# Another order on ScalarE in pass 0, and the state's product in f32r from stacked parts

**Profile.** One profiled execution on the slowest core, in us unless ns is written; L12 is line 12 of the kernel. 1 busy time (PEld: TensorE's weight loads), 2 busy tenths in 40 slices (PEclk: granted clock), 3 DMA queues, 4 the chain that ended last, 5 costly groups with the idle time before them and its releaser, 6 DMA issues.

```text
span 503.3 us, 8449 instructions
## 1 busy us (share of the span) xinstructions
PE 488.1 (97%) x2346; PEld 396.7 (79%) x2362; DVE 377.6 (75%) x975; ACT 305.4 (61%) x567; POOL 321.5 (64%) x311
## 2 busy tenths in 40 slices
PE   8899897999999999999999999999999999999996
PEld 5776676888888887888888887888888888888884
DVE  6687675867778778968888777968888679856664
ACT  4766855556545676457665677457765665565553
POOL 6798787766556675567655675567555665656663
PEclk9999998999999999999999999999999999999999
DMA  8440000000000000000000000000000000000000
GB/s 285 123 132 27 8 20 0 1 1 1 0 1 1 1 2 2 1 1 0 0 0 0 0 0 0 0 0 0 0 0 0 22 1 1 0 23 21 1 1 21
DMA packets 9135, 8.77 MB, mean 17 GB/s; under 512 B 1795, under 2 KB 6932, under 8 KB 9108
## 3 DMA queue, kind: packets, MB, share of 16 engines
q1 hardware_dynamic: 8436, 7.99, 5.3%
q10 hardware_dynamic: 672, 0.46, 0.3%
HBM read 7.40 MB, written 1.05 MB: 17 GB/s over the span
## 4 chain that ended last, share of the span: by engine, by line
PE 85%; POOL 7%; issue 3%; DVE 2%; ACT 1%; DMA 1%; POOLq 0%; DVEq 0%; ACTq 0%
PE ps L1200 26%; PE ps L1206 24%; PE ps L1205 24%; POOL hid_lo L444 3%; PE ps L1034 2%; PE ps L1148 1%; POOL rot L403 1%; POOL rot L405 1%; PE ps L1204 1%; PE ps L1117 1%; PE ps L1202 1%; DMA w_qkv<-w_qkv_dram 1%; PE ps L1186 1%; PE ps L1185 1%; PE ps L1101 1%
## 5 line engine op out<-in xcount | busy, mean ns | idle before, releaser
L444 POOL TENSOR_TENSOR hid_lo<-hid_sb,hid_hi 128x512 fp32r<-128x512 f32 x199 | 257.2, 1293 | 165.3 <-ACT hid_hi L593 165.1
L618 ACT ACTIVATE silu_sb<-ps 128x512 f32<-128x512 f32 x175 | 104.1, 595 | 94.0 <-PE ps L1206 93.1
L973 DVE TENSOR_TENSOR act_sb<-ps,silu_sb 128x512 f32<-128x512 f32 x164 | 112.8, 688 | 62.9 <-PE ps L1206 30.3
L593 ACT ACTIVATE hid_hi<-hid_sb 128x512 fp32r<-128x512 f32 x200 | 125.4, 628 | 50.0 <-DVE hid_sb L954 42.1
L954 DVE TENSOR_TENSOR hid_sb<-ps,act_sb 128x512 f32<-128x512 f32 x166 | 113.5, 684 | 7.5 <-POOL hid_lo L444 2.9
L1200 PE MATMUL ps<-xh,gate_proj_hi 128*128 128x512 f32 (+1 forms) x200 | 86.3, 432 | 0.0
L1200 PE MATMUL ps<-xh,up_proj_hi 128*128 128x512 f32 (+1 forms) x200 | 81.4, 407 | 0.3 <-DVE z L973 0.3
L1200 PE MATMUL ps<-hid_hi,down_proj_hi 128*128 128x512 f32 x200 | 78.2, 391 | 0.2 <-POOL hid_lo L444 0.2
L1206 PE MATMUL ps<-xh,up_proj_lo 128*128 128x512 f32 (+1 forms) x200 | 78.1, 390 | 0.0
L1205 PE MATMUL ps<-xl,up_proj_hi 128*128 128x512 f32 (+1 forms) x200 | 78.0, 390 | 0.0
L1206 PE MATMUL ps<-xh,gate_proj_lo 128*128 128x512 f32 (+1 forms) x192 | 75.2, 392 | 0.0
(11 more groups left out here) (213 smaller groups left out, 579.9 us busy)
## 6 DMA issues: line engine op xcount, KB each, us to landing
stage<-gate_proj_dram SPq DMA_DIRECT2D x5, 320.0 KB, 3.8
stage<-up_proj_dram SPq DMA_DIRECT2D x5, 320.0 KB, 3.1
stage<-down_proj_dram SPq DMA_DIRECT2D x5, 320.0 KB, 4.5
out_dram<-xcur SPq DMA_DIRECT2D x4, 256.0 KB, 2.3
x_tok<-x_dram SPq DMA_DIRECT2D x3, 256.0 KB, 6.3
sin_t<-sin_dram SPq DMA_DIRECT2D x2, 256.0 KB, 4.9
x_tok<-x_dram ACTq DMA_DIRECT2D x1, 256.0 KB, 4.7
cos_t<-cos_dram SPq DMA_DIRECT2D x2, 128.0 KB, 4.3
```

Of the source, the lines that this page charges most:

```text
L444: nc.gpsimd.tensor_tensor(hid_lo[:, u % HBUF, :], hid_sb[:, u % 2, :], hid_hi[:, u % HBUF, :].bitcast(f32), ALU.subtract).then_inc(lo_read ...
L593: nc.scalar.activation(hid_hi[:, u % HBUF, :], hid_sb[:, u % 2, :], ACT.Copy).then_inc(hi_ready, 1)
L618: nc.scalar.activation(silu_sb[:, u % 2, :], bank(PS_G[u % 2]), ACT.Silu).then_inc(silu_ready, 1)
L973: nc.vector.tensor_tensor(dst, bank(PS_U[u % 2]), silu_sb[:, u % 2, :], ALU.mult).then_inc(told, 1)
```

**Starting point.**

| what | before |
|---|---|
| time of the profiled execution | 505.09 us |
| its span | 503.3 us |
| TensorE busy | 488.1 us (97%) |
| VectorE busy | 377.6 us (75%) |
| GpSimd busy | 321.5 us (64%) |
| ScalarE busy | 305.4 us (61%) |
| TensorE busy from 45 to 100 us of the span | 49.56 of 55 us, granted clock 0.97 |
| TensorE busy from 100 to 480 us | all of it, granted clock 1.00 |

**Task.**

```python
x = x + attention(layernorm(x))      # 16 heads of 8, rope on q and k, relu, linear attention
x = x + ffn(layernorm(x))            # router: 4 of 16 experts, 176 wide, plus 2 shared experts
x = x + recurrent(layernorm(x))      # see below
x = x + ffn(layernorm(x))            # the same weights again
# recurrent: combined = x @ W_in + b_in; embed, state_in = combined[:128], combined[128:]
#            gate = sigmoid(combined @ W_g + b_g)
#            state = gate * state + (1 - gate) * state_in      (8 wide, step by step)
#            out = concat(embed, states) @ W_out + b_out
```

**Modification.** In pass 0 ScalarE stores the rotated tile t-1 (`keep_rotated`) just ahead of the values of tile t, a half unit later than before; only the last tile keeps its place. The late routing comes first among ScalarE's side steps, and its normalized rows move from units 7 and 8 to 5.5 and 6. In the recurrence the state (8 rows and one of ones) is split into a high part (two ScalarE copies to f32r, unit 19) and a low part (two VectorE subtractions, unit 20), which stand in four bands of 32 partitions beside the parts of the weights; one f32r product takes the place of the f32 one. The mixing moves from unit 21 to 23, the sum behind it from 22 to 24. The state shares the memory of sin_t, and five copies of zeros on ScalarE clear the stacked tiles at the start.

```diff
-LATE, LATE_RANK, LATE_STATS, LATE_RSTD, LATE_SHIFT, LATE_Z = 2, 1, -1, 1, 7, 7
+LATE, LATE_RANK, LATE_STATS, LATE_RSTD, LATE_SHIFT, LATE_Z = 2, 1, -1, 1, 5, 5.5
-M_GATE, M_SIG, M_G, M_SCAN, M_MIX, M_X = 13, 14, 15, (17, 18), 21, 22
-F_FOLD, F_OUT = 17, 18
+M_GATE, M_SIG, M_G, M_SCAN, M_HIGH, M_LOW, M_MIX, M_X = 13, 14, 15, (17, 18), 19, 20, 23, 24
+F_CLEAR, F_FOLD, F_OUT = 2, 17, 18
...
-        stT = sb("stT", [P, BLK])
+        stT = sin_t[:, 0:BT].rearrange("p t a d -> p (t a d)")
+        st_parts = sb("st_parts", [P, BLK], f32r)
+        w_parts = sb("w_parts", [P, D], f32r)
...
+        def part(tile, n):
+
+            return tile[n * STACK:n * STACK + SD + 1, :]
...
+            def ones_row():
+                yield F_CLEAR
+                pool.wait_ge(rot_mul, 2 * NBLK * BT)
+                nc.gpsimd.memset(stT[0:SD + 1, :], 1.0).then_inc(padded, 1)
...
                 for t in range(BT):
                     yield A_QKV[a][t]
+                    if t:
+                        keep_rotated(a, t - 1)
                     take_values(a, t)
-                    yield A_QKV[a][t] + 0.5
-                    keep_rotated(a, t)
+                yield A_QKV[a][BT - 1] + 0.5
+                keep_rotated(a, BT - 1)
...
-                        yield (LATE_Z if late else R_Z + 1) + half
+                        yield LATE_Z + 0.5 * half if late else R_Z + 1 + half
...
+                yield M_HIGH
+                act.wait_ge(scan_step, SCAN_STEPS * (m + 1))
+                act.wait_ge(x_ready, NBLK + m)
+                for n in (0, 2):
+                    nc.scalar.activation(part(st_parts, n), stT[0:SD + 1, :], ACT.Copy).then_inc(st_high, 1)
...
+            act.wait_ge(padded, 1)
+            for t in range(BT):
+                nc.scalar.activation(st_parts[:, t * P:(t + 1) * P], w_mix_s[:, :], ACT.Copy).then_inc(parts_zero, 1)
+            nc.scalar.activation(w_parts[:, :], w_mix_s[:, :], ACT.Copy).then_inc(parts_zero, 1)
...
-            first_ffn([started(attention(2)), started(attention(3)), started(attend(2, B_LATE)), started(route(1, 1, late=True)),
+            first_ffn([started(route(1, 1, late=True)), started(attention(2)), started(attention(3)), started(attend(2, B_LATE)),
...
+                yield M_LOW
+                dve.wait_ge(st_high, 2 * (m + 1))
+                for n in (1, 3):
+                    nc.vector.tensor_tensor(part(st_parts, n), stT[0:SD + 1, :], part(st_parts, 0).bitcast(f32), ALU.subtract)\
+                        .then_inc(st_low, 1)
...
-                pe.wait_ge(scan_step, SCAN_STEPS * (m + 1))
+                pe.wait_ge(st_high, 2 * (m + 1))
+                pe.wait_ge(st_low, 2 * (m + 1))
                 for t in range(BT):
                     cols = slice(t * P, (t + 1) * P)
                     nc.tensor.matmul(ps[:, PS_A, cols], zT[:, cols], w_mix[:, :], start=True, stop=False)
-                    last = nc.tensor.matmul(ps[:, PS_A, cols], stT[:, cols], w_mix_s[:, :], start=False, stop=True)
+                    last = nc.tensor.matmul(ps[:, PS_A, cols], st_parts[:, cols], w_parts[:, :], start=False, stop=True)
```

More of the change, by code:

```diff
@@ L28 @@
 SMALL = GATE_AT + SD
+STACK = 32
 KVW = D + HEADS
@@ L256, in hybrid_kernel @@
         u_copied = sem("u_copied")
+        parts_zero, st_high, st_low = sem("parts_zero"), sem("st_high"), sem("st_low")
         block = ctx.enter_context(nc.Block())
@@ L266, in hybrid_kernel @@
                  "b_in_s": b_in_s, "w_g": w_g, "w_g_s": w_g_s, "b_small_in": b_small_in, "w_out": w_out, "w_out_s": w_out_s, "keep": keep}
-        LOGIT_STEPS, ROUTE_STEPS, CW_SPLITS, SCAN_STEPS, FOLDED, PADDED = 4, 35, 2 * PARTS - 1, 2, 5, 4
+        LOGIT_STEPS, ROUTE_STEPS, CW_SPLITS, SCAN_STEPS, FOLDED, PADDED = 4, 35, 2 * PARTS - 1, 2, 9, 3
         FFN_BLOCKS = 2 * NBLK
@@ L384, in _ @@
             nc.gpsimd.memset(ln_eps[:, :], LN_EPS).then_inc(pool_const, 1)
+            nc.gpsimd.memset(w_mix_s[:, :], 0.0).then_inc(padded, 1)
             nc.gpsimd.memset(cw_parts[:, :, :], 0.0)
-            nc.gpsimd.memset(stT[:, :], 0.0).then_inc(padded, 1)
-            nc.gpsimd.memset(w_mix_s[:, :], 0.0).then_inc(padded, 1)
             nc.gpsimd.memset(w_small[:, :], 0.0).then_inc(padded, 1)
             nc.gpsimd.memset(carry[:, :], 0.0).then_inc(carry_ready, 1)
-            pool.wait_ge(padded, 1)
-            nc.gpsimd.memset(stT[0:SD + 1, :], 1.0).then_inc(padded, 1)
             def rstd(ln, k):
@@ L468, in _ @@
             ffn(0, [started(route(1, late=True)), started(pieces(weight_lo, PIECE_LO_AT, SPLIT + 1)), started(attention(2)), started(attention(3))])
-            ffn(1, [started(route(2))])
+            ffn(1, [started(route(2)), started(ones_row())])
             with pool.Fori(2, LAST_REC + 1) as p:
@@ L601, in first_ffn @@
                         nc.scalar.activation(silu_sb[:, u % 2, :], bank(PS_G[u % 2]), ACT.Silu).then_inc(silu_ready, 1)
+                    if u == FIRST_C:
+                        beside([r0], UNITS)
                     beside(sides, u - 0.5)
@@ L605, in first_ffn @@
                         nc.scalar.activation(first_product(u), bank(PS_U[u % 2]), ACT.Copy).then_inc(u_copied, 1)
-                    if u == FIRST_C:
-                        beside([r0], UNITS)
                     for v in first_hids(u):
@@ L915, in fold @@
                 nc.vector.tensor_tensor(b_small[:, :], fold_bias, b_small_in[:, :], ALU.add).then_inc(folded, 1)
-                dve.wait_ge(folded, FOLDED - 1)
+                dve.wait_ge(parts_zero, BT + 1)
+                dve.wait_ge(folded, 2)
+                for n in (0, 1):
+                    nc.vector.tensor_copy(part(w_parts, n), w_mix_s[0:SD + 1, :]).then_inc(folded, 1)
+                dve.wait_ge(folded, 6)
+                for n in (2, 3):
+                    nc.vector.tensor_tensor(part(w_parts, n), w_mix_s[0:SD + 1, :], part(w_parts, 0).bitcast(f32), ALU.subtract)\
+                        .then_inc(folded, 1)
                 nc.vector.tensor_scalar(b_half[:, :], b_small[:, :], 0.5, None, ALU.mult).then_inc(folded, 1)
```

**Predicted.** The prediction took TensorE to bound the kernel, busy 488.1 of 503.3 us. From 504.67 it took off 4 (pass 0) and 1.2 (f32r product) and added 2.4 (new waits): about 501.9 us, range 498 to 505.5.

**Effect.** The kernel needs nearly the same time, 0.39% more.

The changed kernel took 506.06 us (median of 6 runs, 505.82 to 506.69) against 503.94 us for the kernel before on the same chip (6 runs, 503.02 to 505.32): ratio 1.0039, interval 1.002 to 1.0058. It is slower by 2.1 us (0.4%), where 2.8 us less were forecast, and it lies outside the range. The executions of the kernel before stand in two groups, at 503.0 to 503.4 and at 504.5 to 505.4 us, the upper at a lower mean granted clock (0.994 to 0.997 against 0.998 to 1.000 in the 18 made beside the experiments); its profile (505.09 us) is of one in the upper group, so a difference of the two traces shows some 1.4 us less than the medians do.

The account below looks back on a forecast made before the run.

Parts of the forecast that it names:

- TensorE is the limit, and only its gaps and the state's product can pay: Whole kernel: TensorE busy 488.1 of 503.3 us, so only its pass 0 gaps and the product with the state can pay.
- Pass 0 gives back about 4 us: Pass 0: storing the rotated tile later and earlier rows recover 4 us of 5.2 us waits and some 1.5 us slow clock.
- The f32r product saves 1.2 us: Mixing: 16 f32 products with the state cost TensorE 3.5 us; one f32r pass each was counted to save 1.2 us.
- New waits cost 0.6 us a block, 2.4 us in all: Mixing, four blocks: added copies and subtractions, with TensorE asking about 1.7 us sooner, bring 0.6 us of waits per block.
- Slower through three things at once: Strongest way to slower: f32r saves nothing, waits 1.5 us or more per block, pass 0 gives 2 us: 508 us; slower 0.13.

**Why the prediction was wrong.**

The measured outcome has one main cause. To split the state in two parts, ScalarE makes two copies (1.27 us) and VectorE two subtractions (1.40 us) in each of four passes, at a place where VectorE has hardly a gap; the mixing that used to hide such a delay now comes behind the products that are delayed. TensorE therefore stands still ahead of the up and the down product of unit 23, and a pass takes 58.48 us instead of 56.83. Four times 1.65 us is 6.6 us (6.0 us by the times below), more than pass 0 gained. With pass 0 changed and the mixing as it was, the kernel took 500.06 us and was faster than before by 0.75%; with all of the change it took 506.06 us.

- **TensorE is the limit, and only its gaps and the state's product can pay.** Right. In every run the time moved as the distance between marks on TensorE did.

- **Pass 0 gives back about 4 us.** Right in its mechanism, and near in size. With the rotated tile stored behind hid_hi (half a unit later, not one unit, as the prediction has it) the wait for the rotated tiles went from 3.9 to 1.8 us; with the rows earlier the wait for them (1.3 us) went away; and so did the 3.4 us at the lower granted clock (0.50) around the end of the long wait. The two edits of pass 0 were not run apart. The two traces show 5.3 us from the logits for pass 0 to those for pass 2, in a trace of before that has the slow clock; the times with this part alone show 3.3 us (500.06 against 503.32; 3.9 against the 503.94 of the main comparison). That VectorE is nearly full there, the reason given for getting back less, was misread: it was busy 11.90 of the 16 us from 64 to 80 us (74%). The copies of zeros at the start cost nothing that shows: the first logits come at 29.77 us, before at 30.31.

- **The f32r product saves 1.2 us.** A guess between two bounds (nothing, and three quarters of 3.5 us) that came out near: it saves 1.7 us. The mixing of a block takes 1.286 us instead of 1.702, 0.42 us less, four times. One product with `w_mix` and one with the state together take 0.335 us instead of 0.445, so the state's product of 128 columns fell from 0.22 to about 0.11 us, half and not a quarter. At 512 columns the trace of before shows nearly a quarter: the f32 gate product of the recurrence takes 0.86 us (from 193.41 to 194.50, less the 0.23 of the f32r product in between), an f32r product 0.23. The Trainium skill says in "FP8 and Floating Point Precision", section "TensorE Precision Notes", that true FP32 takes four passes through the array; if f32r is one such pass, which the section does not say, the state's product would by an estimate from that take 0.055 us here, and the measured half decides.

- **New waits cost 0.6 us a block, 2.4 us in all.** This is the step that failed. They cost 58.48 - (56.85 - 0.42) = 2.05 us a block, 8.2 us in all. The mechanism was in part the one that the prediction named: VectorE's work behind the router's splits, and a TensorE that asks 1.70 us sooner. Three things were missing in the size.
  - The first wait could have been bounded from the trace before. VectorE's product of unit 21 ended at 213.10 us, and TensorE began the up product of unit 23, which needs it, at 215.71; 1.70 us sooner is 214.01. Two subtractions at the prediction's own 0.6 us each put the end at 214.30, 0.3 us too late; at the measured 1.40 us it is 214.50, 0.5 us too late, before anything else is counted.
  - ScalarE's copies were listed in the prediction but not followed to VectorE. They stand ahead of the silu that VectorE's product of unit 20 needs: VectorE idles 0.71 us ahead of it, where before it did not idle. With VectorE's subtractions taken out and the copies kept, a pass still took 57.14 us; by this run 0.71 us of a pass are the copies' and 1.34 us the subtractions'. The copies were not taken out alone.
  - VectorE's second product of a unit (hid_sb), once delayed, delays hid_hi and hid_lo behind it and so the down product (0.46 us of idle time), and after a stall the next matmul starts 0.34 us later instead of 0.23. From start to start TensorE loses 1.07 and 0.11 us at the up product of unit 23, 0.63 and 0.11 at the down product behind it, and 0.04 and 0.11 at the down product one unit earlier: 2.07 us, which is the whole price.

- **Slower through three things at once: no gain by f32r, waits of 1.5 us a block, and only 2 us from pass 0, 508 us** (these terms add up to 508.7). The waits alone were enough: the other two did not happen.

- **Neither part of the mixing's change does it alone.** With the f32 product moved to unit 23 and no parts made, a pass took 56.84 us. With the parts made and thrown away, and the mixing left in unit 21, it took 57.28 us. Together they cost 2.05 us. With all of the change but the mixing one unit sooner, in 22, a pass took 57.16 us and the kernel 500.91 us: the mixing's 1.29 us then lie ahead of the late products and cover them, and what is listed is one wait of 0.41 us for the low part of the state. In no run did the f32r product pay for its parts: the f32 mixing with the new pass 0, at 500.06 us, was not beaten.

The passes, in us from one mixing to the next (all kernels but the first have the change in pass 0):

| kernel | distance |
|---|---|
| before | 56.83 |
| pass 0 changed, f32 mixing in 21 | 56.85 to 56.94 |
| the same, f32 mixing in 23 | 56.83 to 56.94 |
| parts made and not used, f32 mixing in 21 | 57.26 to 57.30 |
| f32r mixing in 23, copies but no subtractions | 57.12 to 57.15 |
| f32r mixing in 22, all of the change | 57.16 to 57.20 |
| f32r mixing in 23, all of the change | 58.47 to 58.48 |

**What to carry to other kernels.**

Work that is put beside a saturated engine has a price by place, not by the mean load of the engine that does it: follow the next thing that this engine owes the saturated one, add the new work in front of it, and compare it with the moment at which it is asked for. A stretch of other work on the saturated engine is a reserve for the rest; moved behind the products that it covered, it no longer helps them. Here the product that reads the new operand did better where it waited 0.4 us for it than one unit later, where it waited for nothing: the difference was 5.2 us.

**What the runs showed of the hardware.**

- Elementwise work on 9 partitions is as long as on 128: the two subtractions of 9x512 took 1.40 us together (0.71 from start to start), one of 128x512 with the same types 0.69; the two copies of 9x512 on ScalarE took 1.27 us, one of 128x512 with the same types 0.63. The Trainium skill says in "VectorE: DVE Perf Modes", section "Why `tensor_reduce` can't reduce along partition axis", that VectorE streams along the free dimension and each partition is a pipeline of its own; the trace agrees.
- An f32r product of 128 columns, here always beside f32 ones, cost about 0.11 us where one of 512 columns took 0.23 from start to start: a quarter of the columns, half of the time. Against f32 it was half at 128 columns (0.22 us) and about a quarter at 512 (0.86 us).
- A wait cost TensorE more than the idle time that is listed for it: with 0.90 us listed, the matmul started 1.07 us later than without a stop, and the one after it came 0.34 us behind, not 0.23. The 0.34 us stood behind each of the two stalls and behind the short one with the parts unused (0.33).
